# A gated cross-attention layer on one core: feed-forward weight work in single steps over slots 14 to 26, three loop passes, and both LoRA products during the first loads

## The chip, the cores and the metric

The kernel runs on one core of a Trainium2 chip, as one program. Its time is the device time of one execution, in microseconds (us). The engines of the core are named as in the profile: PE (TensorE, matrix products and transposes), PEld (its weight loads), DVE (VectorE), ACT (ScalarE), POOL (GpSimd) and SP (SyncE, here only a queue of transfers). Each engine runs its own instructions in their order, and semaphores tie them together.

## What is computed

The input x has 32 batches of 128 tokens with 128 features, and so has the context. All is float32. The reference, cut to what matters (the functions `_L0_xattn_ref` and `_L0_ffn_ref` are written out in short):

```
# attention: 16 heads of 64, queries from layernorm(x), keys and values from ctx
dots = (q @ Wq) (k @ Wk)^T * 64 ** -0.5          # per head
dots = where(key mask, -max, dots); dots = where(causal, -max, dots)
out  = softmax(dots) @ (v @ Wv);  attn = out @ Wo + bo

def fake_quant_weight(w):                         # 8 bits, one scale per matrix
    scale = max(abs(w)) / 127
    return clip(round(w / scale), -128, 127) * scale

def qat_lora_linear(x, W, b, A, B):               # A: 16 x in, B: out x 16
    return x @ fake_quant_weight(W).T + b + 2.0 * (x @ A.T) @ B.T

x = x + tanh(g_xattn) * attn
h = gelu(qat_lora_linear(layernorm(x), W_fc, b_fc, A_fc, B_fc))      # 128 -> 512
x = x + tanh(g_ffn) * qat_lora_linear(h, W_proj, b_proj, A_proj, B_proj)  # 512 -> 128
```

The LoRA branch is linear in the same input as the quantised weight. So the product of the two factors (B and A, of rank 16) can be added to the weight once, ahead of all tokens.

## The kernel before

**Layout and stages.** x, ctx, the mask and all weights stay in SBUF. The attention goes batch by batch. A *slot* b does, on PE: the scores of batch b (L822, into banks A0 to A3), the transposes of the probabilities of batch b-1 (L837, banks T0 and T1), the output projection of batch b-2 (L867, bank O0), jobs of q/k and v projections for batches ahead (L768 to L770, three products each, since a float32 matrix is split into a rounded part `_hi` and a rest `_lo`), every second slot the transpose of the next pair of normalised x (L776), and the heads of batch b-1 (L855, banks O0 and O1). DVE masks the scores and takes the row minimum (L512), copies out of PSUM (L487 v, L526 probT, L533 headT), and does the norm. ACT does the exponentials (L363) and other copies. POOL scales the probabilities (L239) and splits the context.

**Order.** All order is written by hand: each engine has a function `slot(i, c)` for batch 4 i + c. Slots 0 and 1 are written out, then a hardware loop `Fori(0, LOOPS)` runs four slots per pass (with LOOPS = 4: slots 2 to 17), and slots 18 to 33 are written out again. Only the slots that are written out can take a *filler*: extra work for the weights of the feed-forward part, which comes after the attention in groups of four batches (`ups`, `downs`).

**The weight work** (DVE unless said otherwise): `weight_range` in slots 18 and 19 takes the largest absolute value of W_fc and W_proj per partition (L639). PE transposes it in slot 20 (`turn_range`, L981), `weight_max` reduces it, PE transposes it back in slot 21 (`turn_max`, L985), `weight_scale` makes the scales. `quantise(n)` in slots 22 and 23 runs three steps on a 128x512 tile in a row (L657, L660, L663). In slots 24 and 25 PE makes the LoRA products in bank O1 (`lora_ba`, L972 and L975), and `add_lora` adds them to the weight (L677). In slot 26 ACT rounds the first weight to `W1_hi` (L428), and POOL makes `W1_lo` (L317) and the gated second weight `W2T` (L322). The counter `wprep` holds this chain in order. A PE filler stands ahead of the last half of the slot and makes PE wait for `headT_done`. The heads of that slot wait at j = 4 until O1 has been read (`filler_read`).

**The start.** ACT and SP issue the loads, each in its own queue. PE waits for the identity and then runs `warm(12)`: twelve float32 products of the identity with itself into A1 that nobody reads. Then `first_turn` transposes the first two batches (L912), and `first_project` runs their q/k projections (L919) into `FIRST_BANKS` = O0, O1, T0, T1, A2, A3, O0, O1. ACT rounds the weights (L349, `weights_hi`), and DVE and POOL make the rests. The order of ACT at the start: `Wk_hi` first half, `tT_hi` of the first transposes (L405), `Wq_hi` first half, `Wk_hi` and `Wq_hi` second halves, then the copies of q/k out of the banks (L412).

## Time and profile before

| | us |
|---|---|
| median of 3 runs (454.68 to 455.6) | 454.81 |
| the profiled execution, its own time | 453.7 |
| its span, from the first to the last instruction of the trace | 451.9 |
| PE busy, share of the span | 443.2, 98% |
| DVE busy | 344.1, 76% |
| ACT busy | 329.6, 73% |
| POOL busy | 197.7, 44% |

The rows below come from the profiled execution, so a sum over them is made against 453.7 us, which is 1.1 us under the median. 1.8 us of it lie outside the span. Slots are counted from one first scores instruction (L822) to the next. A window of the table by stage that begins with such an instruction is thus one slot. Slots 14 to 29 begin at 175.37, 187.11, 199.07, 210.78, 222.70, 234.44, 246.40, 258.21, 270.45, 282.87, 294.91, 307.85, 321.04, 332.75, 344.67 and 356.41 us.

### The profile page before, as it was taken

The numbers are of one execution on the slowest core, as the hardware profiler recorded it, in microseconds if no ns is written. First come the engines' busy times: TensorE is split into PE (matmuls) and PEld (weight loads), VectorE is DVE, ScalarE is ACT, GpSimd is POOL, SyncE is SP. The second block draws the span as 40 slices with busy tenths as digits, with TensorE's granted clock in tenths as the row PEclk, the third lists the DMA queues.
The fourth block names the chain that finished last, engine by engine and source line by source line (L and its number), as shares of the span: only waits on it lengthen the run. The fifth ranks groups of instructions, "written<-read, shape, count | busy, mean of one in ns | idle before, by whom it ended". The sixth has DMA issues, their size and how long they took to land.

```text
span 451.9 us, 13682 instructions
## 1 busy us (share of the span) xinstructions
PE 443.2 (98%) x4484; PEld 409.3 (91%) x4484; DVE 344.1 (76%) x1681; ACT 329.6 (73%) x1278; POOL 197.7 (44%) x221
## 2 busy tenths in 40 slices
PE   7899999999999999999999999999999999999997
PEld 7789999999999999999999998989999998899897
DVE  5787878787878878787878888978879879745541
ACT  5798777777777777777778888766787778645531
POOL 3574444434454435453535353444455445413420
PEclk9999999999999999999999999999999999999999
DMA  6820000000000000000000000000000000001101
GB/s 210 372 91 2 3 2 1 0 0 0 0 0 0 0 0 0 0 0 0 0 3 1 2 2 2 1 3 1 2 1 2 2 1 4 1 0 49 40 31 71
DMA packets 4636, 10.21 MB, mean 23 GB/s; under 512 B 944, under 2 KB 2000, under 8 KB 4336
## 3 DMA queue, kind: packets, MB, share of 16 engines
q1 hardware_dynamic: 3872, 8.48, 5.0%
q10 hardware_dynamic: 720, 1.18, 0.8%
q8 instruction: 24, 0.39, 0.4%
q14 instruction: 20, 0.16, 0.1%
HBM read 7.56 MB, written 2.10 MB: 21 GB/s over the span
## 4 chain that ended last, share of the span: by engine, by line
PE 92%; DVE 4%; issue 1%; POOL 1%; DMA 1%; ACT 0%; DVEq 0%; POOLq 0%
PE A L822 13%; PE T L837 13%; PE O L855 13%; PE O L867 12%; PE A L768 11%; PE A L770 10%; PE A L769 10%; PE T L1025 6%; DVE v L487 1%; DVE prob L512 1%; POOL prob L239 1%; PE A L776 1%; PE O L994 1%; DMA X<-in_x 1%; PE O L919 0%
## 5 line engine op out<-in xcount | busy, mean ns | idle before, releaser
L239 POOL TENSOR_TENSOR prob<-prob,invsum 128x512 f32<-128x512 f32 x128 | 133.6, 1047 | 195.2 <-DVE invsum L520 195.2
L363 ACT ACTIVATE prob<-prob,rowmin 128x128 f32<-128x128 f32 x512 | 198.2, 394 | 0.0
L512 DVE CUSTOM_DVE_ANT_0 prob<-A,bias 128x128 f32<-128x128 f32 x512 | 112.9, 285 | 16.7 <-PE A L822 15.7
L363 ACT ACTIVATION_READ_ACCUMULATOR prob<-prob,rowmin 128x1 f32 x512 | 99.4, 194 | 0.0
L372 ACT ACTIVATE probT<-T 128x512 f32<-128x512 f32 x64 | 37.7, 588 | 79.3 <-PE T L837 79.3
L837 PE MATMUL T<-ident,prob 128*128 128x128 f32 x512 | 68.9, 277 | 1.1 <-POOL prob L239 1.0
L822 PE MATMUL A<-qk 64*128 64x128 f32 x1024 | 66.0, 278 | 2.1 <-DVE v L487 0.7
L822 PEld LDWEIGHTS A<-qk 64*128 64x128 f32 x1024 | 59.8, 188 | 7.9 <-issue 6.1
L357 ACT ACTIVATE qk<-A 128x512 f32<-128x512 f32 x120 | 64.5, 585 | 2.3 <-PE A L770 1.6
L855 PEld LDWEIGHTS O<-probT,v 128*64 128x64 f32 x1024 | 55.2, 137 | 9.6 <-issue 8.9
L855 PE MATMUL O<-probT,v 128*64 128x128 f32 x1024 | 63.2, 276 | 0.4 <-DVE tT_lo L710 0.4
L867 PE MATMUL O<-Wo_sb,headT 128*128 128x128 f32 x512 | 62.9, 275 | 0.0
L837 PEld LDWEIGHTS T<-ident,prob 128*128 128x128 f32 x512 | 56.3, 141 | 6.5 <-POOL prob L239 1.7
L487 DVE COPY v<-A 128x512 f32<-128x512 f32 x62 | 42.5, 686 | 25.7 <-PE A L770 24.8
L867 PEld LDWEIGHTS O<-Wo_sb,headT 128*128 128x128 f32 x512 | 60.0, 192 | 0.1
L533 DVE COPY headT<-O 128x512 f32<-128x512 f32 x64 | 43.6, 689 | 10.0 <-PE O L855 8.8
L526 DVE COPY probT<-T 128x512 f32<-128x512 f32 x64 | 43.6, 681 | 3.3 <-PE T L837 3.3
L512 DVE DVE_READ_ACCUMULATOR2_ANT rowmin<- 128x1 f32 x512 | 42.4, 83 | 0.0
L438 ACT ACTIVATE v<-A,bfc 128x512 f32<-128x512 f32 x32 | 21.7, 689 | 22.3 <-PE A L770 22.1
L768 PE MATMUL A<-tT_hi,Wq_hi 128*128 128x256 f32 x120 | 35.9, 300 | 0.0
L768 PE MATMUL A<-tT_hi,Wk_hi 128*128 128x256 f32 x120 | 33.4, 279 | 0.0
L769 PE MATMUL A<-tT_lo,Wq_hi 128*128 128x256 f32 x120 | 33.4, 278 | 0.0
(162 smaller groups left out, 735.2 us busy)
## 6 DMA issues: line engine op xcount, KB each, us to landing
CT<-in_ctx SPq DMA_DIRECT2D x1, 1792.0 KB, 11.9
out<-X SPq DMA_DIRECT2D x7, 256.0 KB, 2.0
X<-in_x SPq DMA_DIRECT2D x1, 1664.0 KB, 17.9
prob<-in_L_xattn_Wq ACTq DMA_DIRECT2D x2, 256.0 KB, 5.0
prob<-in_L_xattn_Wk SPq DMA_DIRECT2D x2, 256.0 KB, 4.6
Wo_sb<-in_L_xattn_Wo SPq DMA_DIRECT2D x1, 512.0 KB, 12.6
maskb<-in_mask_BxS_bf SPq DMA_DIRECT2D x1, 448.0 KB, 16.9
CT<-in_ctx SPq DMA_DIRECT2D x2, 128.0 KB, 5.1
```

Source lines behind the costliest of these rows:

```text
L239: pool.tensor_tensor(pr, pr, invsum[:, c % 2, 4 * g:4 * g + 4].unsqueeze(2) .to_broadcast([P, 4, P]), ALU.mult).then_inc(prob_done, 1)
L357: act.activation(qk[:, c % 2, j], bank[:, :].rearrange("p (a t) -> p a t", a=2), ACT.Copy).then_inc(qk_out, 1)
L363: e = act.activation(prob[:, c % 2, h, :], prob[:, c % 2, h, :], ACT.Exp, bias=rowmin[:, c % 2, h:h + 1], scale=-1.0, accum_out=rowsum[:, ...
L487: dve.tensor_copy(v[:, c % 2, w // 2, 512 * (w % 2):512 * (w % 2) + 512], bank[:, :])\
L512: m = dve.tensor_tensor_reduce(prob[:, c % 2, h, :], A[g][:, n * P:n * P + P], bias[:, c % 2, :], 1.0, FMAX, ALU.add, ALU.min, rowmin[:, c ...
L768: pe.matmul(dst, w_hi, m_hi, start=True, stop=False)
L769: pe.matmul(dst, w_hi, m_lo, start=False, stop=False)
L770: return pe.matmul(dst, w_lo, m_hi, start=False, stop=True)
L822: m = pe.matmul(A[2 * (j // 4) + e][:, j % 4 * P:j % 4 * P + P], qk[rows, par, j, 0, q], qk[rows, par, j, 1, q], start=True, stop=True)
L837: t = pe.transpose(T[g % 2][:, n * P:n * P + P], prob[:, c % 2, 4 * g + n, :], ident[:, :])
L855: m = pe.matmul(O[j // 4][DH * e:DH * e + DH, j % 4 * P:j % 4 * P + P], v[:, par, r, col:col + DH], probT[:, place(j, e), :], start=True, ...
L867: m = pe.matmul(O0[:, 0:P], headT[:, j * P:j * P + P], Wo_sb[:, j, :], start=(j == 0), stop=(j == FEATS - 1))
```

## The change

The loop runs three passes in place of four, so slots 14 to 17 are written out too and can take fillers. The weight work is laid out anew over the slots. DVE: `weight_range` in 14 and 15, `weight_max` in 16, `weight_scale` in 17, then one step per slot from 18 to 25 (three of `quantise` and the adding of LoRA as the fourth, for the first weight and then for the second). PE: `turn_range` in 16, `turn_max` in 17. ACT: `W1_hi` in 22. POOL: `W1_lo` in 23, `W2T` in 26. The two LoRA products move to the start of PE's program, behind a `warm` of 6 in place of 12, into A1 and A3. ACT copies them, times 2, to a new tile `Wl` (behind its first and its fourth rounding), so the fourth step adds two SBUF tiles. The four factors come as one 16x1280 transfer, second in ACT's queue. They were four transfers near the end of SP's. `first_project` waits at j = 5 for both copies, since it writes A3.

```diff
-LOOPS = 4
+LOOPS = 3
-            sp.dma_start(Afc[:, :], A_fc).then_inc(ld_lora, 16)
-            sp.dma_start(Apr[:, :], A_proj).then_inc(ld_lora, 16)
-            sp.dma_start(BfcT[:, :], B_fc).then_inc(ld_lora, 16)
-            sp.dma_start(BprT[:, :], B_proj).then_inc(ld_lora, 16)
-            sp.dma_start(bfc[:, :], b_fc).then_inc(ld_lora, 16)
+            sp.dma_start(bfc[:, :], b_fc).then_inc(ld_bfc, 16)
...
             act.dma_start(X[:, 0:2 * P], x[:, 0:2 * P]).then_inc(ld_x0, 16)
+            act.dma_start(factors[:, :], lora).then_inc(ld_lora, 16)
...
+            def lora_copy(n):
+                act.wait_ge(lora_done, n + 1)
+                act.activation(Wl[:, n, :], LORA[n][:, :], ACT.Copy, scale=LORA_SCALE).then_inc(lora_out, 1)
...
             weights_hi(Wk_hi, Wk_raw, 0, ld_wk0).then_inc(w_hi, 1)
+            lora_copy(0)
             act.wait_ge(turn_done, 1)
...
             weights_hi(Wq_hi, Wq_raw, 1, ld_wq1, -SCALE).then_inc(w_hi, 1)
+            lora_copy(1)
...
-            fillers = {26: weight_1_hi, 31: lambda: turned_hi(0), 32: lambda: turned_hi(1)}
+            fillers = {22: weight_1_hi, 31: lambda: turned_hi(0), 32: lambda: turned_hi(1)}
...
+                if step == 0:
+                    d = dve.tensor_scalar(w, Wf[:, n, :], wscale[:, 2 + n:3 + n], ROUND, ALU.mult, ALU.add)
+                elif step == 1:
+                    d = dve.tensor_scalar(w, w, ROUND, QMAX, ALU.subtract, ALU.min)
+                elif step == 2:
+                    d = dve.tensor_scalar(w, w, -QMAX - 1, wscale[:, n:n + 1], ALU.max, ALU.mult)
+                else:
+                    dve.wait_ge(lora_out, n + 1)
+                    d = dve.tensor_tensor(w, Wl[:, n, :], w, ALU.add)
...
-                if b in (18, 19):
-                    weight_range(b - 18)
-                if b == 20:
+                if b in (14, 15):
+                    weight_range(b - 14)
+                if b == 16:
                     weight_max()
-                if b == 21:
+                if b == 17:
                     weight_scale()
-                if b in (22, 23):
-                    quantise(b - 22)
-                if b in (24, 25):
-                    add_lora(b - 24)
+                if 18 <= b < 26:
+                    quantise((b - 18) // 4, (b - 18) % 4)
...
             pe.wait_ge(ident_set, 2)
-            warm(12)
+            warm(6)
+            pe.wait_ge(ld_lora, 16)
+            for n in range(2):
+                lora_ba(n)
             pe.wait_ge(ln_done, 1)
...
-            fillers = {20: turn_range, 21: turn_max, 24: lambda: lora_ba(0), 25: lambda: lora_ba(1),
-                       31: lambda: turn_x(0), 32: lambda: turn_x(1)}
+            fillers = {16: turn_range, 17: turn_max, 31: lambda: turn_x(0), 32: lambda: turn_x(1)}
```

PE at the start of the program, before and after (the products into A1 are `warm`, those from `factors` the LoRA products):

```order
L926 MATMUL A<-ident 128x128 [waits ident_set]
L926 MATMUL A<-ident 128x128 x11
L912 MATMUL A<-ident,xn 128x128 [waits ln_done]
L912 MATMUL A<-ident,xn 128x128
L919 MATMUL O<-tT_hi,Wk_hi 128x256 [waits w_hi,c0_lo]
```

```order
L925 MATMUL A<-ident 128x128 [waits ident_set]
L925 MATMUL A<-ident 128x128 x5
L929 MATMUL A<-factors 128x512 [waits ld_lora]
L932 MATMUL A<-factors 128x128 x4
L911 MATMUL A<-ident,xn 128x128 [waits ln_done]
L911 MATMUL A<-ident,xn 128x128
```

The five LoRA products now stand between the warm ones and the first transposes, behind a wait for the transfer of the factors.

ACT at the start of the program, before and after (the first rows are issues of transfers):

```order
L340 DMA X<-in_x 128x256
L341 DMA prob<-in_L_xattn_Wq 128x512
...
L349 ACT_TABLE_LOAD
L349 ACTIVATE Wk_hi<-prob 128x512 [waits ld_wk0]
L405 ACTIVATE tT_hi<-A 128x256 [waits turn_done]
L349 ACTIVATE Wq_hi<-prob 128x512 [waits ld_wq0]
L349 ACTIVATE Wk_hi<-prob 128x512 [waits ld_wk1]
L349 ACTIVATE Wq_hi<-prob 128x512 [waits ld_wq1]
L412 ACTIVATE qk<-O 128x512 [waits qk_done]
```

```order
L338 DMA X<-in_x 128x256
L339 DMA factors<-in_lora 16x1280
L340 DMA prob<-in_L_xattn_Wq 128x512
...
L348 ACT_TABLE_LOAD
L348 ACTIVATE Wk_hi<-prob 128x512 [waits ld_wk0]
L352 ACTIVATE Wl<-A 128x512 [waits lora_done]
L409 ACTIVATE tT_hi<-A 128x256 [waits turn_done]
L348 ACTIVATE Wq_hi<-prob 128x512 [waits ld_wq0]
L348 ACTIVATE Wk_hi<-prob 128x512 [waits ld_wk1]
L348 ACTIVATE Wq_hi<-prob 128x512 [waits ld_wq1]
L352 ACTIVATE Wl<-A 128x512 [waits lora_done]
L417 ACTIVATE qk<-O 128x512 [waits qk_done]
```

One issue and two copies are new; the first copy stands ahead of `tT_hi`.

DVE in slot 22, from the first v copy to the copies of the heads, before and after:

```order
L487 COPY v<-A 128x512 [waits v_done]
L520 RECIPROCAL invsum<-rowsum 128x4 [waits exp_done]
L657 TENSOR_SCALAR Wt<-Wf,wscale 128x512 [waits wprep]
L660 TENSOR_SCALAR Wt<-Wt 128x512 [waits wprep]
L663 TENSOR_SCALAR Wt<-Wt,wscale 128x512 [waits wprep]
L456 BN_STATS stats<-X 128x6 x2
...
L465 TENSOR_SCALAR meanvar<-meanvar 128x2 [waits ln_stats]
L520 RECIPROCAL invsum<-rowsum 128x4 [waits exp_done]
L487 COPY v<-A 128x512 [waits v_done]
```

```order
L492 COPY v<-A 128x512 [waits v_done]
L525 RECIPROCAL invsum<-rowsum 128x4 [waits exp_done]
L665 TENSOR_SCALAR Wt<-Wf,wscale 128x512 [waits wprep]
L461 BN_STATS stats<-X 128x6 x2
...
L470 TENSOR_SCALAR meanvar<-meanvar 128x2 [waits ln_stats]
L525 RECIPROCAL invsum<-rowsum 128x4 [waits exp_done]
```

Two of the three steps on 128x512 that stood ahead of the second v copy are gone from this slot. They, and those of the second weight, stand one by one at the same place of slots 18 to 25.

## Rows read from the trace of the kernel before

**Rows 1.** The page, engines: busy us (share) and instructions.

```profile
PE 443.2 (98%) x4484; PEld 409.3 (91%) x4484; DVE 344.1 (76%) x1681; ACT 329.6 (73%) x1278; POOL 197.7 (44%) x221
```

**Rows 2.** Busy time by stretch, slots 16 to 25 (length, each engine's busy us).

```profile
199.07:210.78 11.71, 11.71 (x128) 10.89 (x128) 9.15 (x49) 9.17 (x40) 4.86 (x5) 1.00 0.00 0
210.78:222.70 11.92, 11.92 (x130) 11.16 (x130) 9.92 (x47) 9.37 (x41) 5.87 (x8) 1.00 0.00 0
222.70:234.44 11.74, 11.74 (x128) 10.91 (x128) 9.41 (x50) 9.32 (x40) 4.86 (x5) 1.00 0.01 3
234.44:246.40 11.96, 11.96 (x130) 11.19 (x130) 10.45 (x48) 9.37 (x40) 5.87 (x8) 1.00 0.01 1
246.40:258.21 11.81, 11.81 (x129) 10.97 (x129) 9.66 (x51) 9.27 (x39) 4.63 (x5) 1.00 0.01 2
258.21:270.45 12.24, 12.24 (x132) 11.35 (x131) 10.27 (x50) 9.56 (x40) 6.10 (x9) 1.00 0.01 2
270.45:282.87 12.42, 11.71 (x128) 10.86 (x127) 10.31 (x52) 9.21 (x39) 4.59 (x5) 1.00 0.01 2
282.87:294.91 12.04, 12.04 (x130) 11.28 (x130) 11.62 (x51) 9.36 (x39) 5.47 (x7) 1.00 0.00 1
294.91:307.85 12.94, 12.94 (x131) 11.23 (x130) 9.72 (x51) 9.54 (x39) 5.82 (x7) 1.00 0.01 3
307.85:321.04 13.19, 13.19 (x138) 12.18 (x138) 10.45 (x48) 9.71 (x40) 5.86 (x8) 1.00 0.01 1
```

**Rows 3.** The same view, sum of slots 2 to 5, one loop pass.

```profile
sum 47.31, PE 47.31 PEld 44.14 DVE 38.30 ACT 37.73 POOL 22.72; mean PE 11.83 PEld 11.03 DVE 9.57 ACT 9.43 POOL 5.68
```

**Rows 4.** The chain that ended last, slots 22 to 25: start us, us, what.

```profile
279.41 1.16 DVE Wt L660
...
299.71 1.05 PE O L972 x2
...
312.65 1.08 PE O L975 x8
```

**Rows 5.** Timeline of DVE, slot 14, its second v copy.

```profile
185.25 0.69 DVE L487 COPY v<-A 128x512 f32<-128x512 f32 x1
```

**Rows 6.** The chain at its start: start us, us, what.

```profile
0.73 3.00 DMA X<-in_x
```

**Rows 7.** Timeline of the start: start us, us, instruction, idle before.

```profile
1.53 4.35 PE L926 MATMUL A<-ident 128*128 128x128 f32 x24 [1.53 <-POOL ident L217]
...
2.13 0.45 ACTq L343 DMA_DIRECT2D X<-in_x  x1
...
6.39 0.44 PE L912 MATMUL A<-ident,xn 128*128 128x128 f32 x2 [0.51 <-DVE xn L473]
...
6.86 0.39 ACT L405 ACTIVATE tT_hi<-A 128x256 fp32r<-128x256 f32 x1 [0.94 <-PE A L912]
...
8.95 0.49 DVE L456 BATCH_NORM_STATS2 stats<-X 128x6 f32<-128x128 f32 x2 [0.46 <-DMA X<-in_x]
...
9.33 0.60 ACT L412 ACTIVATE qk<-O 128x512 f32<-128x512 f32 x1 [0.53 <-PE O L919]
...
11.14 0.68 DVE L602 COPY qk<-T 128x512 f32<-128x512 f32 x1
...
11.97 1.16 PE L822 MATMUL A<-qk 64*128 64x128 f32 x16
```

**Rows 8.** Warm products, early weight loads and late passes: ns min/median/max, first and last start.

```profile
L926 PEld LDWEIGHTS A<-ident x8: 286/333/333, 1.5 to 3.0; 128*128 128x128 f32 x8
...
L926 PE MATMUL A<-ident x8: 275/275/275, 4.8 to 5.6; 128*128 128x128 f32 x8
```

**Rows 9.** The page, transfers: KB each, median us from issue to landing.

```profile
X<-in_x ACTq DMA_DIRECT2D x1, 256.0 KB, 6.8
...
Afc<-in_L_ffn_A_fc SPq DMA_DIRECT2D x1, 8.0 KB, 12.5
```

**Rows 10.** Both transfers of Wq: us to landing, minimum, median, maximum.

```profile
DMA to landing us min/median/max: 4.3/5.0/5.7
```

More of the change, by code:

```diff
@@ L53, in jobs_of, with build @@
     return JOBS if pair_there(i, c, 1) else LAST_JOBS if there(i, c) else []
-def build(nc, x, ctx, mask, g_xattn, g_ffn, Wq, Wk, Wv, Wo, bo, W_fc, b_fc, A_fc, B_fc, W_proj,
-          b_proj, A_proj, B_proj, out):
+def build(nc, x, ctx, mask, g_xattn, g_ffn, Wq, Wk, Wv, Wo, bo, W_fc, b_fc, W_proj, b_proj, lora, out):
     st = ExitStack()
@@ L102, in build @@
         bfc = sb("bfc", [P, CHUNKS])
-        Afc = sb("Afc", [RANK, P])
-        Apr = sb("Apr", [RANK, FF])
-        BfcT = sb("BfcT", [RANK, FF])
-        BprT = sb("BprT", [RANK, P])
+        factors = sb("factors", [RANK, 2 * (P + FF)])
+        Wl = sb("Wl", [P, 2, FF])
         wabs = sb("wabs", [P, 2])
@@ L110, in build @@
         wscale = sb("wscale", [P, 4])
+        Afc, BfcT = factors[:, 0:P], factors[:, P:P + FF]
+        Apr, BprT = factors[:, P + FF:P + 2 * FF], factors[:, P + 2 * FF:]
         Wq_raw, Wk_raw = (prob[:, n, 0:8].rearrange("p h j -> p (h j)") for n in range(2))
@@ L426, in weight_1_hi @@
             def weight_1_hi():
-                act.wait_ge(wprep, 13)
+                act.wait_ge(wprep, 10)
                 act.activation(W1_hi[:, :], Wt[:, 0, :], ACT.Copy).then_inc(w1_hi_ready, 1)
@@ L653, in weight_scale, with quantise @@
                 dve.reciprocal(wscale[:, 2:4], wscale[:, 0:2]).then_inc(wprep, 1)
-            def quantise(n):
-                dve.wait_ge(wprep, 6 + 3 * n)
-                dve.tensor_scalar(Wt[:, n, :], Wf[:, n, :], wscale[:, 2 + n:3 + n], ROUND,
-                                  ALU.mult, ALU.add).then_inc(wprep, 1)
-                dve.wait_ge(wprep, 7 + 3 * n)
-                dve.tensor_scalar(Wt[:, n, :], Wt[:, n, :], ROUND, QMAX, ALU.subtract, ALU.min)\
-                    .then_inc(wprep, 1)
-                dve.wait_ge(wprep, 8 + 3 * n)
-                dve.tensor_scalar(Wt[:, n, :], Wt[:, n, :], -QMAX - 1, wscale[:, n:n + 1],
-                                  ALU.max, ALU.mult).then_inc(wprep, 1)
+            def quantise(n, step):
+                w, k = Wt[:, n, :], 6 + 4 * n + step
+                dve.wait_ge(wprep, k)
+                if step == 0:
[7 more added lines that the diff above has]
+                    d = dve.tensor_tensor(w, Wl[:, n, :], w, ALU.add)
+                d.then_inc(wprep, 1)
             slot(0, 0)
@@ L672, in _ @@
                     slot(i, c)
-            def add_lora(n):
-                dve.wait_ge(wprep, 12)
-                dve.wait_ge(lora_ready, n + 1)
-                dve.scalar_tensor_tensor(out=Wt[:, n, :], in0=O1[:, :], scalar=LORA_SCALE,
-                                         in1=Wt[:, n, :], op0=ALU.mult, op1=ALU.add)\
-                    .then_inc(wprep, 1)
             def group_stats(c):
@@ L870, in project @@
                     m.then_inc(y_done, 1)
-            filler_read = {20: (wprep, 3), 21: (wprep, 5), 24: (wprep, 13), 25: (wprep, 14),
-                           31: (f_lo, 1), 32: (f_lo, 2)}
+            filler_read = {16: (wprep, 3), 17: (wprep, 5), 31: (f_lo, 1), 32: (f_lo, 2)}
             def slot(i, c, filler=None):
@@ L926, in warm, with lora_ba @@
                     pe.matmul(A1[:, 0:P], ident[:, :], ident[:, :], start=True, stop=True)
+            def lora_ba(n):
+                if n == 0:
+                    m = pe.matmul(LORA[n][:, :], Afc, BfcT, start=True, stop=True)
+                else:
+                    for c in range(CHUNKS):
+                        m = pe.matmul(LORA[n][:, c * P:c * P + P], Apr[:, c * P:c * P + P], BprT,
+                                      start=True, stop=True)
+                m.then_inc(lora_done, 1)
             pe.wait_ge(ident_set, 2)
-            warm(12)
+            warm(6)
+            pe.wait_ge(ld_lora, 16)
+            for n in range(2):
+                lora_ba(n)
             pe.wait_ge(ln_done, 1)
@@ L967, in _ @@
                     slot(i, c)
-            def lora_ba(n):
-                pe.wait_ge(ld_lora, 80)
-                if n == 0:
-                    m = pe.matmul(O1[:, :], Afc[:, :], BfcT[:, :], start=True, stop=True)
-                else:
-                    for c in range(CHUNKS):
-                        m = pe.matmul(O1[:, c * P:c * P + P], Apr[:, c * P:c * P + P], BprT[:, :],
-                                      start=True, stop=True)
-                m.then_inc(lora_ready, 1)
             def turn_range():
@@ L1067, in lay, with layouts @@
     return np.ascontiguousarray(a)
+def layouts(inputs):
+    laid = {name: lay(name, np.asarray(inputs[name])) for name in _INS}
+    laid["lora"] = np.concatenate([lay(name, np.asarray(inputs[name])) for name in _LORA], axis=1)
+    return laid
 def kernel(**inputs):
@@ L1075 @@
     arrays, args = {}, []
-    for name in _INS:
-        a = lay(name, np.asarray(inputs[name]))
+    for name, a in layouts(inputs).items():
         arrays[f"in_{name}"] = a
```

21 lines of the change are left out of this document (13 added, 8 removed).

## The prediction

> **What bounds the kernel now.** I read the engines' busy times first. PE is busy for 443.2 of 451.9 us and DVE for 344.1 [rows 1]. So in most of the program only what PE does, or waits for, counts. Then I cut the span into slots and read their lengths [rows 2]. The reader should see two things there. In nearly every slot PE's busy time equals the slot's length, which means that PE has no gap. And the slots without PE filler alternate between about 11.71 or 11.74 us (even) and 11.92 or 11.96 us (odd, with one more transpose). These are the base lengths, with a period of four slots. The slots that exceed them are those with the weight work:
>
> slot 20: 11.81 against 11.71 (as slot 16), +0.10; slot 21: 12.24 against 11.92, +0.32; slot 22: 12.42 against 11.74 (as slot 18), +0.68; slot 23: 12.04 against 11.96, +0.08; slot 24: 12.94 against 11.71, +1.23; slot 25: 13.19 against 11.92, +1.27. Together 3.68 us.
>
> Last I read the chain that ended last for what each excess is [rows 4]. In slot 24 it is the first LoRA product (1.05 us), in slot 25 the second (1.08 us). Slot 22 is the only one of the ten where PE's busy time (11.71) falls short of the length. There the chain leaves PE and runs through DVE: v copy, the quantise steps, the norm's statistics, the second v copy, and then PE's scores. At the start the chain is another one: transfers, DVE, ACT and PE take turns [rows 6, 7].
>
> **The middle: what goes.** The LoRA products leave slots 24 and 25. With them goes the whole excess of these slots, 1.23 + 1.27 = 2.50 us: 2.13 us are the products by their own rows, and the rest stands at their place on PE, which waits for the head copies ahead of them and restarts behind them. I take all of it, since slots 18 and 19, which differ only by the missing PE filler, show no rest; the lower end is 2.13. The stall of slot 22 goes too (0.68), and the 0.08 of slot 23, since no slot has more than one quantise step. The two transposes (0.10 and 0.32) move from slots 20 and 21 to 16 and 17, which are at the same place of the period, and cost the same. So the middle gives 2.50 + 0.68 + 0.08 = 3.26 us, with a lower end of 2.9.
>
> **The middle: what comes.** Eight slots get one DVE step each, ahead of the second v copy, which the next slot's scores wait for. In slot 14, without filler, that copy ends at 185.25 + 0.69 = 185.94 [rows 5], and the next scores start at 187.11. The room is 1.17 us, plus the time that the copy would have waited for PE anyway. The longest step is L660 with 1.16 us [rows 4]. This kind falls on slots 19 and 23, odd ones, and slot 23 before carried all three steps for 0.08 us. The two other kinds are short: in slot 23 DVE was busy for 11.62 us against 9.92 in slot 17, 1.7 us for all three steps [rows 2]. The fourth step now reads Wl from SBUF in place of O1. The slots 18 and 19 before each carried a whole-tile reduction and show the base length [rows 2]; DVE was busy 0.3 and 0.5 us longer there than in slots 16 and 17. So I cost the eight steps, and weight_range in 14 and 15, at nothing. DVE's spare time hides them; were it gone, a step would cost at most its own length, as in slot 22. For the range I allow 0.1 us in each of four even slots, 0.4 us.
>
> ACT's rounding of W1 moves from slot 26 to 22, and is 0.6 us in an engine that is busy for 9.2 of 12.4 us there [rows 2]. Queued behind it are q/k copies; its data (wprep 10) is there since slot 21, so it does not wait. POOL's W1_lo moves to slot 23. POOL is busy for 5.5 us in that slot. What is queued behind is the next scaling of probabilities. Both at nothing. The five small transfers at the end of SP's queue become one; what is behind them there are the stores of the end. Nothing.
>
> **The loop.** Slots 14 to 17 are written out. One pass of the loop takes 47.31 us [rows 3]. Written out, slots 18 and 19 take 11.74 + 11.96, and slots 16 and 17 of the loop 11.71 + 11.92, together 47.33. PE shows no time for the jump or the register work. So the fourth pass gives back nothing. The Trainium skill says in "Runtime: NRT & Kernel Launch", section "Instruction fetch mechanics", that a taken branch to a target outside the fetched window stalls the engine. By that rule one jump less would be a gain of its own; the equal lengths say that on PE it is none here.
>
> **The start: transfers.** The factors are 16 x 1280 x 4 bytes = 80 KB, put second in ACT's queue. That queue lands 128 KB of x at 0.73 + 3.00 = 3.73 [rows 6]. Its issues follow each other by 0.47 us, as the fourth starts at 2.13 [rows 7]. So the Wq halves land at 1.2 + 4.3 = 5.5 and 1.67 + 5.7 = 7.4 [rows 10], and 256 KB of x at 2.13 + 6.8 = 8.93 [rows 9]. Each 256 KB take 1.6 to 1.9 us, and 80 KB by that 0.50 to 0.59 us. SP's queue moves as much beside it; where the factors get both shares it is half, 0.27 us. I take 0.5: the factors land at about 4.25, and all behind them in ACT's queue is 0.5 later. Wq has room for that: its first half (now 6.0) is rounded behind tT_hi at 6.86, its second (now 7.9) two roundings later. The second piece of x has none: DVE waits for it for 0.46 us and starts at 8.95. Behind that stand the second half of Wq_lo and two q/k copies, the last of which ends at 11.14 + 0.68 = 11.82, and PE's first scores start at 11.97 behind it [rows 7]. DVE has no pause there beyond a short one in the statistics. So this delay passes nearly whole: +0.45 us (0.25 to 0.6).
>
> The Trainium skill, "DMA: Bandwidth & Descriptors", section "Queues, rings and completion order", says that each transfer engine takes turns between the queues by whole packets. The factors come in rows of 5 KB where the weights have 2 KB. If a row makes a packet, ACT's queue would get more than its half while they pass, and the delay would be nearer 0.35 us by estimate. No row here tells.
>
> **The start: PE.** The warm products are 24 passes in 4.35 us, from 1.53 to 5.88 [rows 7]. Eight weight loads begin between 1.5 and 3.0, one per 0.22 us, and eight passes between 4.8 and 5.6, one per 0.115 us [rows 8]. So PE ran first at the lower of its two rates (1.2 GHz) and then at 2.4, although the column of the granted clock reads full. With 23 steps from 1.5 to 5.6, 13 were slow, which puts the change at 4.4. Six warm products are 12 passes and end at 1.53 + 12 x 0.22 = 4.2, about when the factors land. The LoRA products take 1.05 + 1.08 us at the full rate [rows 4], so they end at 4.25 + 2.13 = 6.4. The transposes started at 6.39, so they are late by about 0.05 us. At the lower rate until 5.0 it would be 0.35 us late. Either fits under the 0.45 of the transfer, as the two delays run side by side and meet at the scores of 11.97.
>
> **The start: ACT.** The issue adds 0.45 us ahead of Wk_hi, where ACT waited for a transfer anyway. ACT was done with Wk_hi at 5.92, since it sat idle for 0.94 us ahead of tT_hi at 6.86 [rows 7]. The first copy is of the shape of the q/k copy (0.60) and runs from 5.9 to 6.5. It is hidden; without that cover it costs up to 0.6. The second copy stands where ACT sat idle for 0.53 us [rows 7]; it may make the q/k copy 0.05 late. `first_project` reaches j = 5 a microsecond later.
>
> **Sum.** 453.7 - 3.26 + 0.45 = 450.9 for the profiled execution. The median of the runs lies 1.1 above it, so 454.8 - 2.8 = 452.0 us.
>
> **Rivals.**
> (a) PE stays at the lower rate through the LoRA products, because six warm products are too few or the wait for the factors breaks them off. Then the products take about 1.8 + 1.8 us (0.22 us per pass of 128 columns, eight passes each, a pass of 512 columns counted as four), end at 7.9, and the transposes are 1.5 us late. This passes whole to the scores of 11.97. Gain 3.26 - 1.5 = 1.8: 453.0. For it: in the row of before the rate rose only at 4.4, after unbroken work since 1.53. Against it: PE works on with hardly a break. The Trainium skill, "TensorE: Matmul & The Clock Gate", section "What's actually happening", says that the throttled state is the default and activity lifts it, and that the point varies from run to run.
> (b) The factors cost nothing at the start, because their large rows slip in between. The gain is 3.26 whole: 451.5.
> (c) DVE's room is smaller than I read. Each of the ten slots with a DVE filler pays 0.1 to 0.2 us, as slot 20 paid 0.10. That is about 1.5 us: 453.5, a gain of 1.3.
> (d) The slower side: PE, which runs in order, waits for the factors ahead of the first transposes. Before, the small factor loads took 12.5 us to land [rows 9], at the end of a full queue. If a load of 16 rows is slow in itself, and lands later than 4.3 by D, PE is late by D. From D = 3.3 the gain is gone; with 12.5 us to land, at 13.7, the loss is 9.4 and the time 454.8 - 3.3 + 9.4 = 461. Against it: its place is second in the queue, and x, which is first, landed in 3.0 us.
> (e) The weight work moves but the slots keep their lengths, because the excess of 24 and 25 is not the products. Against it: PE has no gap there, and the rows name them. 454.5.
>
> **How the numbers follow.** Forecast 0.60, (a) 0.17, (b) 0.11, (c) 0.06, (d) 0.03, (e) 0.03. The most likely case spans 451.5 to 452.7 with its unknown costs. The range takes in (b), (a) and the better part of (c), and 0.3 us for the scatter of the median: 451.1 to 453.6. About 0.2% (0.9 us) is what a measurement of this kernel can tell from no change. Faster by more: the forecast, (a), (b) and most of (c), 0.91. Within: (e) and a rest, 0.06. Slower: 0.03.
>
> **What would show it.** Slots 18 to 25 at 11.7 and 11.9 us each, with no L972 or L975 in them; slots 16 and 17 at 11.8 and 12.2; no DVE link in the chain between 40 and 370 us. At the start: the second statistics of DVE near 9.4 in place of 8.95, the first scores near 12.4 in place of 11.97, the transposes within 0.4 of 6.39. First scores later than 13 mean (a) or (d). A slot above its base length with PE busy below it means (c). Scores at 11.97 mean (b).

## The result and the profile after

The changed kernel takes **453.67 us** (median of 11 runs, 453.05 to 453.94), the kernel before, on the same chip, 454.68 (11 runs, 453.94 to 456.16). The ratio is 0.9978, 95% interval 0.9969 to 0.9987: faster by 1.0 us. The forecast was 452.0 with a range of 451.1 to 453.6. The sign is right, the size is not: 2.8 us were forecast and the time lies above the range.

I first read the same view as [rows 2], at the changed kernel's own slots: 16 to 19, 24 and 25.

```profile
202.24:214.06 11.82, 11.82 (x130) 10.98 (x129) 9.66 (x51) 9.28 (x39) 4.64 (x5) 1.00 0.01 2
214.06:226.30 12.24, 12.24 (x132) 11.35 (x131) 10.27 (x50) 9.55 (x40) 6.10 (x9) 1.00 0.01 2
226.30:238.01 11.71, 11.71 (x129) 10.89 (x128) 9.23 (x50) 9.15 (x39) 5.00 (x5) 1.00 0.01 2
238.01:249.93 11.92, 11.92 (x130) 11.16 (x130) 10.22 (x48) 9.36 (x40) 5.92 (x7) 1.00 0.00 1
...
297.26:309.00 11.74, 11.74 (x129) 10.91 (x128) 9.23 (x50) 9.24 (x40) 6.27 (x6) 1.00 0.01 2
309.00:320.95 11.95, 11.95 (x130) 11.18 (x130) 10.46 (x48) 9.37 (x40) 6.03 (x7) 1.00 0.00 1
```

Slots 18 and 19, 24 and 25 have their base lengths, 11.7 and 11.9 us, and so have the four between them. Slots 16 and 17, which took over the transposes, have 11.82 and 12.24, the values that slots 20 and 21 had. PE's busy time equals the length in all of them. The middle is what was forecast.

The gain of the middle can be read off the chain of waits, where each slot's scores are one piece. These are slots 2 and 30 of the changed kernel.

```profile
36.57 1.98 PE A L822 x32
...
368.06 1.99 PE A L822 x32
```

They lie 331.49 us apart. A second profiled run of the kernel before has 34.51 and 369.24, which is 334.73, and the first one 334.76. So the middle gave 3.24 to 3.27 us, against 3.26 in the forecast.

The rest was lost ahead of slot 2. This is the chain at the start of the changed kernel, to be held against [rows 6].

```profile
1.19 0.45 ACTq L339
...
1.66 7.43 DMA prob<-in_L_xattn_Wq
...
9.12 0.64 ACT Wq_hi L348
...
9.78 0.70 DVE Wq_lo L596
...
10.62 1.06 PE O L918 x6
11.68 1.28 PE T L918 x6
12.96 1.28 PE A L918 x6
14.24 0.97 PE O L918 x6
15.22 1.14 PE A L822 x16
```

The first half of Wq, which I had given "room", is the start's longest link. It is issued at 1.66 and lands at 9.09, 7.4 us later; in the profile before the shorter of the two took 4.3 and the longer 5.7 [rows 10]. The second thing to see is the length of the PE pieces: six projection passes take 1.06 us, then 1.28 and 1.28.

The timeline of the same stretch gives the steps that the prediction had named (columns as in [rows 7]).

```profile
4.51 1.12 PE L929 MATMUL A<-factors 16*128 16x512 f32 x2
...
5.48 1.05 PE L932 MATMUL A<-factors 16*128 16x128 f32 x8
...
6.46 0.44 PE L911 MATMUL A<-ident,xn 128*128 128x128 f32 x2
...
9.12 0.63 ACT L348 ACTIVATE Wq_hi<-prob 128x512 fp32r<-128x512 f32 x1 [1.80 <-DMA prob<-in_L_xattn_Wq]
...
10.62 0.36 PE L918 MATMUL O<-tT_hi,Wq_hi 128*128 128x256 f32 x1 [2.34 <-DVE Wq_lo L596]
...
11.38 0.49 DVE L461 BATCH_NORM_STATS2 stats<-X 128x6 f32<-128x128 f32 x2 [0.90 <-DMA X<-in_x]
...
15.15 1.05 PE L822 MATMUL A<-qk 64*128 64x128 f32 x14
```

In this execution PE kept the forecast: products at the full rate, transposes at 6.46 instead of 6.39. Then it stood for 2.34 us until Wq was rounded. The second piece of x started its statistics at 11.38, where 9.4 was forecast, and the first scores came at 15.15, where 12.4 was forecast and 11.97 stood before.

The view by stretches shows what PE did after that wait (length, busy times of PE, PEld, DVE, ACT and POOL, granted clock, transfers' share, GB/s).

```profile
8.00:10.00 2.00, 0.28 (x3) 0.08 (x1) 0.22 (x1) 0.88 (x2) 0.00 (x0) 1.00 0.93 335
10.00:12.00 2.00, 1.38 (x9) 1.41 (x10) 0.96 (x3) 1.97 (x5) 1.28 (x1) 0.82 0.59 201
12.00:14.00 2.00, 2.00 (x11) 2.00 (x11) 1.96 (x6) 1.54 (x3) 1.08 (x1) 0.50 0.85 346
14.00:16.00 2.00, 2.00 (x22) 1.87 (x22) 0.96 (x4) 0.00 (x0) 0.99 (x2) 0.82 0.94 400
```

PE was busy for 0.28 us of the stretch from 8 to 10. Behind it the granted clock is 0.50 (the lower level, 1.2 GHz) from 12 to 14, and the projections follow each other by 0.21 us instead of 0.12. DVE's statistics came 2.43 us later than in the profile before, the scores 3.18 later, so about 0.75 us of the loss is PE's lower rate.

Last, how much of the 3.2 us is the change's? The same view of a second run of the kernel before has

```profile
10.14 0.49 DVE L456 BATCH_NORM_STATS2 stats<-X 128x6 f32<-128x128 f32 x2 [1.84 <-DMA X<-in_x]
...
13.16 1.16 PE L822 MATMUL A<-qk 64*128 64x128 f32 x16
```

So the profile on which the prediction rests had a start 1.2 us quicker than this one (11.97), through transfers that landed sooner. The 1.1 us between that profile's time and the median were this, and not a constant offset. The times of the experiments below say what the change itself costs.

### The profile page after: what moved, and what is told of

Read it like the earlier page. It is cut to its first block, busy times and chain, and to the rows that moved or that the text cites. A ratio compares the mean times of both kernels' runs of the same rounds, so it can differ in the third digit from the quotient of the medians.

```text
span 451.9 us, 13485 instructions
## 1 busy us (share of the span) xinstructions
PE 442.4 (98%) x4472; PEld 409.1 (91%) x4472; DVE 342.3 (76%) x1681; ACT 330.1 (73%) x1280; POOL 198.8 (44%) x221
## 4 chain that ended last, share of the span: by engine, by line
PE 93%; DVE 2%; DMA 2%; issue 1%; POOL 1%; ACTq 0%; ACT 0%; POOLq 0%; DVEq 0%
PE A L822 13%; PE O L855 13%; PE T L837 13%; PE O L867 12%; PE A L768 11%; PE A L770 11%; PE A L769 11%; PE T L1028 6%; DMA prob<-in_L_xattn_Wq 2%; DVE prob L517 1%; POOL prob L236 1%; PE A L776 1%; PE O L997 1%; DVE v L492 1%; PE O L918 0%
## 5 line engine op out<-in xcount | busy, mean ns | idle before, releaser
L822 PE MATMUL A<-qk 64*128 64x128 f32 x1024 | 66.0, 278 | 1.4 <-ACT qk L360 0.7
L822 PEld LDWEIGHTS A<-qk 64*128 64x128 f32 x1024 | 59.7, 188 | 7.0 <-issue 5.1
```

Of the source, the lines that this page charges most:

```text
L822: m = pe.matmul(A[2 * (j // 4) + e][:, j % 4 * P:j % 4 * P + P], qk[rows, par, j, 0, q], qk[rows, par, j, 1, q], start=True, stop=True)
```

## The experiments

The kernel before ran beside each group: 454.2, 454.3, 454.2 and 454.0 us in the four. All medians are in the table after the last group. "First scores" is the start of the first `L822` matmul.

**The first group** cuts the change in parts. One kernel has only the middle.

```
 # the changed kernel
-act.dma_start(factors[:, :], lora).then_inc(ld_lora, 16)
-lora_copy(0) ... lora_copy(1)
-d = dve.tensor_tensor(w, Wl[:, n, :], w, ALU.add)
+d = dve.tensor_tensor(w, Wf[:, n, :], w, ALU.add)
-warm(6) ... for n in range(2): lora_ba(n)
+warm(12)
```

> The changed kernel with the start of the kernel before: warm(12), no factor transfer at all, no products and no copies of them. LoRA is left out of the weights (the fourth step adds the raw weight tile instead, at the same cost), so the output is not the reference's. All theories that put the loss into the start: the middle's gain shows whole, slots 2 to 30 take 3.3 us less than before, the first scores stand at 12.0 us, the time is about 3.3 us below the kernel before (ratio 0.993). If the median of the kernel before holds start delays that the changed one does not have, less or more by up to 1 us. Theory L (three passes or the unrolled code cost something outside the slots that I compared): the time stays above the kernel before minus 2.

Measured: 451.18 us against 454.21, ratio 0.9933 (0.9919 to 0.9946), 3.0 us less. Slot 2 to slot 30 took 331.48 us. The middle is confirmed in the runs too, within their interval: the single steps and the unrolled pass cost nothing, and the moved transposes nothing new. The changed kernel gained 1.0 us against the kernel beside it where this one gained 3.0, so its start costs 2.0 us (2.5 by the medians themselves).

Two kernels have only the transfer, on the kernel before: once as the change makes it (it replaces the four factor transfers of SP's queue), once the same 80 KB in 128 short rows, beside those four.

```
 act.dma_start(X[:, 0:2 * P], x[:, 0:2 * P]).then_inc(ld_x0, 16)
+act.dma_start(factors[:, :], lora).then_inc(ld_lora, 16)        # one kernel: 16 rows of 5 KB
+act.dma_start(scratch[:, :], extra).then_inc(ld_extra, 16)      # the other: 128 rows of 640 B
 act.dma_start(Wq_raw[:, 0:HALF], Wq[:, 0:HALF]).then_inc(ld_wq0, 16)
```

> The kernel before with one edit: the four factor loads at the end of SP's queue are replaced by the one 16x1280 transfer, second in ACT's queue. Products, warm(12) and weight work stay where they were. Theory S (the transfer alone spoils the start, by its shape of 16 rows of 5 KB): the first half of Wq lands near 9 us as in the changed kernel (7.4 us after its issue, not 4.3), the first q projections of PE begin near 10.6 instead of 8.64, and the time is 1 to 3 us above the kernel before. Theory B (only its bytes count, 80 KB behind x): Wq lands near 6.0, DVE's second statistics at 9.4, the time is 0.3 to 0.6 us above the kernel before. Theory P (the products on PE and the copies on ACT do the harm): no change beyond 0.3 us.

> The kernel before with one transfer more, second in ACT's queue: the same 80 KB, but as 128 rows of 640 bytes into a scratch tile that nobody reads. The four factor loads stay. Theory S (shape): Wq's first half lands near 6 us, PE's first q projections begin by 8.7 to 9.0, and the time is at most 0.6 us above the kernel before. Theory B (bytes or the place in the queue): the same picture as with the 16-row transfer, whatever that is: if that one lands Wq at 9, this one does too, with 1 to 3 us lost.

Measured: 455.84 and 455.69 us against 454.21, ratios 1.0032 (1.0021 to 1.0044) and 1.0035 (1.0024 to 1.0047). The transfer alone costs 1.5 to 1.6 us, three times the forecast's 0.45, and the rows' shape makes no difference that these intervals can tell.

**The second group** asks whether it is the bytes. It puts 8 KB and 160 KB in the same place, in 128 rows.

> The kernel before with one transfer more, second in ACT's queue, of 8 KB only (128 rows of 64 bytes, read by nobody). With 80 KB in the same number of rows the loss was 1.5 us. If the loss goes with the bytes: 0.1 to 0.3 us. If it goes with the transfer as such (its issue of 0.47 us, its 128 rows, its turn in the queue): 1 us or more again.

> The same with 160 KB (128 rows of 1280 bytes). If the loss goes with the bytes: about 2.5 to 3 us, first scores 1 to 1.5 us later than with 80 KB. If it goes with the transfer as such: 1.5 us as with 80 KB.

Measured: 455.74 (1.0029, 1.0017 to 1.0041) and 456.27 us (1.0039, 1.0026 to 1.0052) against 454.27. A tenth of the bytes costs the same 1.5 us, so the bytes are not its cause. Twice the bytes cost 2.0, and this kernel's profile (a granted clock of 0.996 over the run, passes 0.21 us apart from 11.8 us on) shows where the rest may come from: PE's lower rate. In the profile with 8 KB, Wq's halves took 7.8 and 8.5 us to land, and ACT waited for them.

```profile
9.44 0.63 ACT L352 ACTIVATE Wq_hi<-prob 128x512 fp32r<-128x512 f32 x1 [2.11 <-DMA prob<-in_L_xattn_Wq]
```

The same group has the products without the transfer, and the changed kernel once more. Without the transfer the factors are zeros, written by DVE, so the LoRA term is left out.

```
 # the changed kernel
-act.dma_start(factors[:, :], lora).then_inc(ld_lora, 16)
+dve.memset(factors[:, :], 0.0).then_inc(ld_lora, 16)
```

> The changed kernel without the transfer of the factors: DVE, idle at the start, sets the factor tile to zero, and PE's two products, the six warm ones and ACT's copies stay at the start. The LoRA term is thus zero and the output is not the reference's. If the queue alone makes the loss of the start (theory Q): the time falls to that of the kernel with the middle alone, 3.0 us below the kernel before, within 0.4. If PE's products and the shorter warm-up hold a part (theory P): the time stays 0.4 to 2 us above that, and the trace shows the first transposes or the copy tT_hi late, or matmul passes 0.22 us apart behind 6.5 us.

> The changed kernel once more on the chip of these runs. It gives a second profile of its start. If the start of the first profile is typical: Wq's first half lands 6 to 8 us after its issue, first scores at 14.5 to 15.5 us, slots 2 to 30 in 331.5 us, and 0.5 to 1.5 us below the kernel before. If the late landing and the clock of that profile were a rare event: first scores near 12.5 and 2 to 3 us below.

Measured: products only 452.9 us (450.6 to 453.6 in 9 runs; ratio 0.996, 0.9943 to 0.9978); the changed kernel again 453.68 (0.9984, 0.9975 to 0.9993). Without the transfer the changed kernel still gains only 1.4 us where the middle alone gains 3.0, and its runs spread over 3 us, where the middle alone spreads over 0.3. So the products have a cost of their own, and it varies. The second profile of the changed kernel shows how. The chain's start there is

```profile
1.18 3.67 DMA factors<-in_lora
...
4.90 2.07 PE A L929 x2
6.97 1.71 PE A L932 x8
8.68 0.62 PE A L911 x2
9.30 0.85 PE O L918 x4
10.15 0.85 PE T L918 x4
11.01 0.43 PE O L918 x2
11.43 0.43 PE T L918 x2
11.86 1.28 PE O L918 x6
13.14 1.07 PE T L918 x5
```

This is rival (a): the products take 2.07 + 1.71 us, nearly twice their time, the transposes come at 8.6, and the projections behind them still follow each other by 0.21 us, up to 14.2. The first scores were at 15.71. (The view by stretches gives a granted clock of 1.00 there; as in [rows 8], it is the spacing of the passes that shows the rate.)

**The third group** takes the transfer away and leaves only the later issue, and moves 8 KB behind Wq.

```
 # the kernel before, one kernel each
 act.dma_start(X[:, 0:2 * P], x[:, 0:2 * P]).then_inc(ld_x0, 16)
+act.wait_ge(consts_set, 3)
 act.dma_start(Wq_raw[:, 0:HALF], Wq[:, 0:HALF]).then_inc(ld_wq0, 16)
...
 act.dma_start(Wq_raw[:, HALF:], Wq[:, HALF:]).then_inc(ld_wq1, 16)
+act.dma_start(scratch[:, :], extra).then_inc(ld_extra, 16)
 act.dma_start(X[:, 2 * P:6 * P], x[:, 2 * P:6 * P]).then_inc(ld_x1, 16)
```

> The kernel before with one wait and no transfer more: ACT waits for the constants of POOL (about 1.75 us) between its first issue (x) and that of Wq, so Wq and all behind it are issued about 0.55 us later, as behind the factors. An added transfer of 8, 80 or 160 KB at this place cost 1.5, 1.5 and 2.0 us. If the later issue of Wq makes the loss (theory I: SP's queue gets ahead of ACT's): Wq's first half lands at 8 us or later again and the time is 1.2 to 1.7 us above the kernel before. If it takes a transfer in the queue (theory T): 0.5 us or less.

> The kernel before with the 8 KB transfer fourth in ACT's queue, behind both halves of Wq and ahead of the second piece of x. If what counts is that Wq comes later in the queue: Wq lands near 5.5 and 7.5 us as before, and the time is at most 0.6 us above the kernel before. If each more transfer ahead of the second piece of x costs the same wherever it stands: 1.2 to 1.7 us again, with that piece landing past 10.5 us.

Measured: the bare wait 456.5 us, 1.0048 (1.0035 to 1.0062), 2.3 us slower; the 8 KB behind Wq 454.67, 1.0009 (1.0 to 1.0018), 0.5 us slower. Not a byte was added in the first of these. This is its timeline:

```profile
1.75 0.34 ACTq L342 DMA_DIRECT2D prob<-in_L_xattn_Wq  x1
...
8.04 0.63 ACT L350 ACTIVATE Wq_hi<-prob 128x512 fp32r<-128x512 f32 x1 [0.96 <-DMA prob<-in_L_xattn_Wq]
...
10.81 0.49 DVE L457 BATCH_NORM_STATS2 stats<-X 128x6 f32<-128x128 f32 x2 [1.42 <-DMA X<-in_x]
```

The issue is 0.6 us later than the 1.17 of before, and the first half needs 6.3 us where it needed 4.3. The chain of the same profile shows which transfer the scores waited for last:

```profile
2.60 8.18 DMA X<-in_x
10.81 0.50 DVE stats L457 x2
...
13.83 1.18 PE A L823 x16
```

It is the second piece of x, as the forecast had it, and not Wq. The scores start 3.02 us behind its statistics, as they do in both profiles of before (8.95 and 11.97, 10.14 and 13.16). But the piece lands at 10.8. The 8 KB behind Wq issue it just as late (2.62 in place of 2.13) and leave Wq's issue alone. There it lands at 9.9, and the kernel costs what the forecast had put down for such a delay. So most of the price hangs on the moment at which Wq is handed to its queue, while SP's queue, with Wk, mask and Wv, goes on, and it reaches the scores through the transfer behind Wq.

The 2.3 us of the bare wait are more than the wait itself. Its two runs with a full granted clock took 455.5 and 455.8 us, 1.3 to 1.6 above the kernel before, like the transfers. Its three others have a mean granted clock of 0.996 and took 456.5 to 457.0. The two runs of the 160 KB with 0.996 (456.6 and 456.8) lie above its three others (455.8 to 456.3) too. The profiles of the 160 KB and of the changed kernel, both of runs with 0.996, show PE at its lower rate behind the wait for Wq. I take the three for the same, about 1 us each; no profile of the wait alone fell on one.

The group also repeats the products without the transfer, and the kernel before.

> The kernel with the products at the start and no transfer, once more, for a second profile, since its runs lay between 450.6 and 453.6 us. Its first profile (451.78) had the products in 1.4 and 1.05 us and the first transposes at 6.6. If the spread is the rate of PE (the point where it rises from the lower level): a run near 453.3 shows the products in about 2.1 and 1.9 us, the first transposes past 8 and the first scores near 15, and a run near 451 shows them as in the first profile. If the spread comes from landings: Wq or x is late and the products are fast.

> The kernel before once more, for a second profile of its start. The first was of 453.7 us, below nearly all its timed runs, with the second piece of x landing at 8.9 us and first scores at 11.97. In the kernels with its start and the new middle they stood at 9.7 to 9.9 and 12.7 to 13.0. If the first profile was a lucky start: first scores at 12.5 to 13.5 here and slots 2 to 30 in 334.8 us as before.

Measured: 453.26 us (450.9 to 453.8 in 10 runs) and 454.44 (453.85 to 454.81). The first repeats the spread; its profile again fell on a quick run (450.93 us, products in 1.35 + 1.05 us). So that the longer runs of this kernel are those with slow products is inferred from the changed kernel's second profile; no profile of this one shows it.

**The last group** changes how many warm products stand ahead of the LoRA products, still without the transfer: none, and twelve.

> The kernel with the products at the start and no transfer (factor tile set to zero by DVE at 1.1 to 2.2 us, LoRA thus zero), now without any warm product. With six of them its runs spread from 450.6 to 453.8 with medians of 452.9 and 453.3, while the kernel without products at the start had 451.2 within 0.3. Theory R (rate: in most runs PE is still at its lower rate there, so products behind the warm ones end past 8 us and hold up the first transposes): the products now run from 2.2 to about 6 us even at the lower rate, the first transposes start near 6.4, and the time is 451.2 to 451.8 with a spread under 1 us. Theory C (the copies on ACT or the products as such cost, whatever the rate): the median stays at 452.5 or more. If the missing warm products leave PE slow in the first projections behind: first scores a microsecond late or more, and a time between.

> The same with twelve warm products ahead of the two LoRA products. Theory R: the products end at 8 us at the earliest, 1.6 us late in every run, and 453.0 to 454.0 with a small spread. Theory C: as with six, 452.9 to 453.3.

Measured: none 451.11 us (450.6 to 451.8), twelve 451.91 (451.6 to 452.3). Both beat six (452.9 and 453.3), and both spread over about 1 us where six spread over 3. The two timelines show two different reasons. Without warm products:

```profile
2.34 2.04 PE L929 MATMUL A<-factors 16*128 16x512 f32 x2 [2.34 <-DVE factors L609]
...
4.17 1.91 PE L932 MATMUL A<-factors 16*128 16x128 f32 x8
6.05 0.69 PE L911 MATMUL A<-ident,xn 128*128 128x128 f32 x2
...
8.96 0.49 DVE L460 BATCH_NORM_STATS2 stats<-X 128x6 f32<-128x128 f32 x2 [0.56 <-DMA X<-in_x]
```

With twelve:

```profile
6.38 1.12 PE L929 MATMUL A<-factors 16*128 16x512 f32 x2
7.34 1.05 PE L932 MATMUL A<-factors 16*128 16x128 f32 x8
8.32 0.44 PE L911 MATMUL A<-ident,xn 128*128 128x128 f32 x2
```

With none, the products run at the low rate but early, and the transposes are on time; the low rate lasts until 9.3 us, over the first projections. With twelve they run at the high rate, behind a PE that had worked at it, and the transposes are 1.9 us later than in [rows 7]; still the time is only 1.0 us above the middle alone, each taken against the kernel before beside it. I had expected 453 to 454 there, from the late transposes: that missed. Late transposes with full rate behind them cost little; what the changed kernel's second profile has besides is a low rate that lasts over the projections, until 14.2 us.

**A version without both costs** ran in the first group and again in the last. It has all of the change's middle, the twelve warm products of before, the factors last in ACT's queue, and the products in PE's pauses of slots 0 and 1.

```
 # the changed kernel
-act.dma_start(factors[:, :], lora).then_inc(ld_lora, 16)      # was second
 ...
+act.dma_start(factors[:, :], lora).then_inc(ld_lora, 16)      # now last
-warm(6) ... for n in range(2): lora_ba(n)
+warm(12)
 ...
 slot(0, 0)
+pe.wait_ge(ld_lora, 16)
+pe.wait_ge(qk0_dve, 4)
+lora_ba(0)
 slot(0, 1)          # lora_ba(1) inside it, behind its first score job
```

Both products go to bank O1, and DVE copies them in these slots.

> The changed kernel with warm(12), the factor transfer last in ACT's queue in place of second, and the two products in gaps of PE in slots 0 and 1 (behind the jobs of slot 0, where PE sat idle near 21.2 to 21.8 us of the trace of before, and ahead of the third transposes of slot 1, idle near 26.8 to 27.8). Both use bank O1, and DVE copies them to Wl where it sat idle. All is computed. If the factor transfer's place is what spoils the start: the first scores stand at 12.0 us again, the products cost 0 to 0.6 us in the gaps, and the time is 2.7 to 3.3 us below the kernel before (ratio 0.993 to 0.994). If a 16-row transfer hurts whatever is in flight beside it wherever it stands: the loads behind it in SP's queue (ctx and x, needed from 23 us on) are late, and 1 us or more is lost again.

> The version with the factor transfer last in ACT's queue and the products in gaps of slots 0 and 1, once more, for a second profile and a narrower interval. Its first median was 451.65, 2.6 us below the kernel before. If that holds: 451.3 to 452.0, first scores near 12.8, the second piece of x landing near 9.8 as in the kernel before.

Measured: 451.65 us against 454.21 (0.9943, 0.9929 to 0.9957) and 451.8 against 453.97 (0.9947, 0.9933 to 0.996). Its first scores come at 12.73 us, and this is what the products are there:

```profile
21.77 1.12 PE L935 MATMUL O<-factors 16*128 16x512 f32 x2
...
27.22 1.15 PE L938 MATMUL O<-factors 16*128 16x128 f32 x8
```

It computes everything, is 2.2 to 2.6 us faster than the kernel before, and by the medians 1.9 to 2.0 faster than the changed one. It lies 0.5 to 0.9 us above the middle alone, which has no LoRA at all.

| kernel | us | against before | profiled run | first scores | second statistics | Wq lands after |
|---|---|---|---|---|---|---|
| before, second profile | 454.44 | +0.2 | 454.79 | 13.16 | 10.14 | 4.3, 7.2 |
| changed | 453.67 | -1.0 | 453.68 | 15.15 | 11.38 | 7.4, 8.1 |
| changed, again | 453.68 | -0.6 | 454.13 | 15.71 | 11.63 | 7.6, 8.3 |
| middle only | 451.18 | -3.0 | 451.41 | 12.98 | 9.96 | 4.3, 6.4 |
| transfer, 16 rows, 80 KB | 455.84 | +1.6 | 455.88 | 14.24 | 11.21 | 6.6, 7.8 |
| transfer, 128 rows, 80 KB | 455.69 | +1.5 | 454.94 | 13.30 | 10.28 | 5.8, 6.8 |
| transfer, 8 KB | 455.74 | +1.5 | 456.34 | 14.74 | 11.72 | 7.8, 8.5 |
| transfer, 160 KB | 456.27 | +2.0 | 456.75 | 14.92 | 11.35 | 7.4, 8.2 |
| wait alone | 456.50 | +2.3 | 455.51 | 13.83 | 10.81 | 6.3, 7.5 |
| 8 KB behind Wq | 454.67 | +0.5 | 454.56 | 12.90 | 9.88 | 4.8, 6.2 |
| products only, six warm | 452.9 | -1.4 | 451.78 | 13.35 | 10.33 | 4.3, 7.3 |
| the same again | 453.26 | -0.9 | 450.93 | 12.38 | 9.36 | 4.2, 6.4 |
| products only, none warm | 451.11 | -2.9 | 450.76 | 12.21 | 8.96 | 4.1, 6.3 |
| products only, twelve warm | 451.91 | -2.1 | 451.91 | 13.54 | 10.34 | 4.3, 7.0 |
| products in the pauses | 451.65 | -2.6 | 451.44 | 12.73 | 9.71 | 4.3, 6.4 |
| the same again | 451.80 | -2.2 | 451.55 | 12.87 | 9.85 | 4.3, 6.7 |

"Against before" is against the runs beside it; the last four columns are from the one profiled run.

One subtraction ties the table together: the profiled run's time less its first scores. It is 441.6 to 441.8 us in all eight profiles with the old middle, 438.4 to 438.6 in the seven with the new one, and 438.7 in the two with the products in the pauses. So the middle gives 3.2 us in every one of them, the products cost 0.2 to 0.3 us in the pauses, and all else that differs between these kernels stands ahead of the first scores. It also warns of single profiles: the wait alone and the 128 rows of 80 KB were profiled in the quickest of their runs. By this sum, the run that has their median time had its first scores near 14.8 and 14.1, not at 13.83 and 13.30.

## Why the prediction was right and wrong, step by step

- **The middle, what goes (3.26 us): right.** 3.27 in the profile, 3.0 in the runs of the middle alone. The whole excess of slots 24 and 25 went, the stall of slot 22 too, and the transposes cost in slots 16 and 17 what they had cost in 20 and 21.
- **The middle, what comes, and the loop (0): right.** Only slots 16 and 17 are above their base lengths, by the transposes. Rival (c), DVE's room, and rival (e), slots that keep their lengths, are refuted by the windows. The rule on taken branches from the Trainium skill ("Runtime: NRT & Kernel Launch", section "Instruction fetch mechanics"), which the prediction cited, gives no gain on PE here either: the 3.26 us of the forecast leave nothing of the measured 3.24 to 3.27 for it.
- **The start, transfers (+0.45): this is the step that failed.** I costed the factors by their bytes, let them push back the second piece of x by that much, and gave Wq "room". Measured, the transfer costs 1.5 to 1.6 us on its own, with 8 KB as with 80. No bytes at all but a later issue cost 1.3 to 1.6 at the full rate (2.3 by the median), and the same 8 KB behind Wq 0.5. So the price does not belong to the bytes but to pushing Wq's issue back by 0.5 us, which made Wq land 2 to 4 us later. The path was right and its delay mis-sized: in four of the five kernels that have only the transfer or the wait, the scores still waited last for the second piece of x, whose statistics came at 10.3 to 11.7 where 9.4 was forecast. In the changed kernel the "room" failed as well. The first half of Wq landed at 9.09, PE stood still for it, and its lower rate behind that added the last 0.75 us. The cited rule on turns by packets (the Trainium skill, "DMA: Bandwidth & Descriptors", "Queues, rings and completion order") had led me to an estimate of 0.35. The equal times of 16 rows of 5 KB and 128 rows of 640 B (455.84 and 455.69) show no effect of the row size on this price.
- **The start, PE (hidden): right in one profile, wrong in the other.** In the first the products ended in time. In the second they ran at the low rate, as rival (a) had it: 2.07 + 1.71 us against the 1.8 + 1.8 that I gave it, transposes at 8.6 instead of 7.9. The runs without the transfer show it as a loss of its own, 1.6 to 2.1 us against the middle alone; 0.2 of it is left with no warm products, 1.0 with twelve. I had given it a chance of 0.17. My sign for it, first scores later than 13, does not tell it apart: in the first profile they came at 15.15 with quick products, from the late Wq.
- **The start, ACT (hidden): not contradicted.** The first copy started at 5.67 in the profile after, ahead of transposes that ACT waited for anyway.
- **The base.** I took the profiled start of before as typical and the 1.1 us to the median as an offset that stays. A second profile has its first scores 1.2 us later. The forecast's arithmetic on the median bore this, since both ends moved, but "the second statistics at 8.95" was a lucky number, and the slack of everything beside it was read from one draw.
- **The sum.** The transfer alone costs 1.5 to 1.6, uncertain products alone 1.6 to 2.1, both together 2.0 to 2.4 (a gain of 1.0 and 0.6 instead of 3.0). They run side by side and meet at the first scores, so they don't add up. Rival (b), free factors, is refuted; rival (d), factors that land late, too: they landed 3.3 and 3.7 us after their issue, and PE waited for them 0.35 and 0.45 us. The slower side was nearer than I had it all the same: a start that cost 0.6 to 1.0 us more would have left nothing.

**Open.** Why half a microsecond at the issue becomes 2 to 4 us at the landing. The transfers as a whole move less in that stretch. From 3.5 to 7.5 us, in two halves, the kernel before moved 305 and 248 GB/s and the one with the bare wait 210 and 255. The changed one:

```profile
3.50:5.50 2.00, 1.94 (x8) 1.16 (x8) 1.54 (x8) 1.90 (x2) 0.71 (x1) 1.00 0.90 236
5.50:7.50 2.00, 2.00 (x18) 1.88 (x17) 1.16 (x4) 0.99 (x3) 0.00 (x0) 1.00 0.58 185
```

Over the 4 us that is 990 to 1114 KB in the nine profiles with Wq's issue at 1.17, and 828 to 986 KB in the seven with a later one. But the first profile of the products alone, with the issue at 1.19, moved only 886 KB, and its Wq landed after 4.3 and 7.3 us, like that of before in its second profile. So the total goes down with the later issue in most profiles, but it does not by itself decide when Wq lands; neither it nor the order of the two queues was tried apart. Open too is why runs of the changed kernel with a mean granted clock of 0.996 (453.5 to 453.72 us) are no longer than those with 1.0 (453.05 to 453.94); the second profile, whose column reads 1.00 at the low rate, suggests that the others lost it earlier. Open too is what decides, from run to run, whether six warm products lift PE's rate in time.

## What to carry to other kernels

A small transfer in front of the loads that the start waits for is priced by what it does to their issue, not by its bytes: put it last in the queue, and measure a bare wait in its place before believing a sum of bytes. Read which transfer the chain waits for last: here the added one delayed the one three places behind it. Work moved "under the loads" on PE is hidden only if PE's rate is known there; a pause behind the first scores, at the full rate, was the better place by 2 us. And before a start of 12 us is costed to a tenth, look at two profiles of it: here they differed by 1.2 us.

## What was not expected of the hardware

- A later issue by 0.5 to 0.6 us made a transfer of 256 KB land 6.3 to 7.8 us after its issue instead of 4.3, with 0, 8, 80 or 160 KB ahead of it (the one exception, 5.8, is the 80 KB in 128 rows).
- The two products over 16 rows took 1.12 + 1.05 us at the high rate and 2.07 + 1.91 at the low one, and PE could stay at the low one from 4.9 to 14.2 us although it worked without a pause. The Trainium skill, "TensorE: Matmul & The Clock Gate", section "What's actually happening", calls the throttled state the default, which activity releases. The low rate at the start agrees with it; but in this run 9.3 us of work without a pause had not released it.
- In the first profile of the changed kernel the rate fell behind a pause of 2.3 us and stayed low for about 3 us (granted clock 0.50), so that the pause cost more than its own length.
